# A four-layer conditional residual network on one Trainium2 core: five weight slots, split LoRA builds, four banks for the last down products

## What was changed

There are five raw slots in place of four, and six own L3 slots in place of eight, so that the memory stays about the same; batches 6 to 15 of L3 now use raw slots.

The LoRA builds use split products. ScalarE's `lora_scale` writes the high part `lora_hi` directly, at the old places. VectorE makes the low part in 16 new operations `lora_low(b)`: one per step of group 2 (batches 0 to 3), two per step of group 3 (batches 4 to 11), two each in units 0 and 1 (12 to 15). As is split once, the high part on ScalarE ahead of group 1, the low part on GpSimd after the routing. `lora_build` waits for the low parts.

L3's down products go through four banks in place of two, so that of batch b waits for the output of batch b - 4.

```diff
-    W3_SLOTS = 8
+    W3_SLOTS = 6
-    RAW_SLOTS, SPLIT_SLOTS, DN_SLOTS, X_SLOTS, PROD_SLOTS = 4, 3, 3, 3, 3
+    RAW_SLOTS, SPLIT_SLOTS, DN_SLOTS, X_SLOTS, PROD_SLOTS = 5, 3, 3, 3, 3
...
-        lora_bs = sb("lora_bs", [P, B, P])
+        lora_a_hi, lora_a_lo = sb("lora_a_hi", [P, P], F32R), sb("lora_a_lo", [P, P], F32R)
+        lora_hi, lora_lo = sb("lora_hi", [P, B, P], F32R), sb("lora_lo", [P, B, P], F32R)
...
             w_lo(2, 3)
             place()
+            pool.wait_ge(lora_a_hi_done, 1)
+            pool.tensor_tensor(lora_a_lo[:], l2_raw[:, 1, :], lora_a_hi[:].bitcast(F32),
+                               ALU.subtract).then_inc(lora_a_lo_done, 1)
...
-                pe.wait_ge(lora_bs_done, (g + 1) * BG)
-                pe.matmul(bank_of(BUILD_UNIT[g]), l2_raw[:, 1, :],
-                          lora_bs[:, g * BG:(g + 1) * BG, :].rearrange("p b o -> p (b o)"),
-                          start=True, stop=True).then_inc(l2_w_done, 1)
+                pe.wait_ge(lora_a_lo_done, 1)
+                pe.wait_ge(lora_lo_done, (g + 1) * BG)
+                bs = slice(g * BG, (g + 1) * BG)
+                split3(bank_of(BUILD_UNIT[g]), lora_a_hi[:], lora_a_lo[:],
+                       lora_hi[:, bs, :].rearrange("p b o -> p (b o)"), lora_lo[:, bs, :].rearrange("p b o -> p (b o)"),
+                       True, True).then_inc(l2_w_done, 1)
...
-                if b < 2:
+                if b < BG:
                     pe.wait_ge(x3_done, b + 1)
                 else:
-                    pe.wait_ge(out_done, b - 1)
+                    pe.wait_ge(out_done, b - BG + 1)
                 for c in range(NC3):
                     pe.wait_ge(hid3_done, b * NC3 + c + 1)
-                    mm = pe.matmul(yy[:, b % 2, 0:S], w[:, col + 2 * H3 + c * P:col + 2 * H3 + (c + 1) * P], hid3[:, b % BG, c * S:(c + 1) * S],
+                    mm = pe.matmul(yy[:, b % BG, 0:S], w[:, col + 2 * H3 + c * P:col + 2 * H3 + (c + 1) * P], hid3[:, b % BG, c * S:(c + 1) * S],
...
             def lora_scale(b):
-                act.activation(lora_bs[:, bass.ds(b, 1), :].rearrange("p a n -> p (a n)"), l2_raw[:, 2, :], ACT.Copy,
-                               scale=cond_rep2[:, bass.ds(b, 1)]).then_inc(lora_bs_done, 1)
+                act.activation(lora_hi[:, bass.ds(b, 1), :].rearrange("p a n -> p (a n)"), l2_raw[:, 2, :], ACT.Copy,
+                               scale=cond_rep2[:, bass.ds(b, 1)]).then_inc(lora_hi_done, 1)
...
             act.wait_ge(setup_dve, 2)
+            act.activation(lora_a_hi[:], l2_raw[:, 1, :], ACT.Copy).then_inc(lora_a_hi_done, 1)
...
+            def lora_low(b):
+                dve.wait_ge(lora_hi_done, b + 1)
+                dve.scalar_tensor_tensor(out=lora_lo[:, b, :], in0=l2_raw[:, 2, :], scalar=cond_rep2[:, b:b + 1],
+                                         in1=lora_hi[:, b, :].bitcast(F32), op0=ALU.mult,
+                                         op1=ALU.subtract).then_inc(lora_lo_done, 1)
...
+                    if g == 2:
+                        lora_low(c)
+                    if g == 3:
+                        lora_low(NC + 2 * c)
+                        lora_low(NC + 2 * c + 1)
                     if not first and c == 2:
                         shared_y(g - 1)
...
+                if u < 2:
+                    lora_low(B - 4 + 2 * u)
+                    lora_low(B - 4 + 2 * u + 1)
...
-                dve.scalar_tensor_tensor(out=x3T[:, c], in0=yy[:, j % 2, 0:S], scalar=bias3(b, 2 * NC3),
+                dve.scalar_tensor_tensor(out=x3T[:, c], in0=yy[:, j, 0:S], scalar=bias3(b, 2 * NC3),
```

More of the change, by code:

```diff
@@ L207, in cond_resid_kernel @@
         ex_gelu_done, ex_prod_done, x2_done = sem("ex_gelu_done"), sem("ex_prod_done"), sem("x2_done")
-        lora_bs_done, l2_w_done, l2_w_ready, l2_x_done, x3_done = (
-            sem("lora_bs_done"), sem("l2_w_done"), sem("l2_w_ready"), sem("l2_x_done"), sem("x3_done"))
+        lora_a_hi_done, lora_a_lo_done = sem("lora_a_hi_done"), sem("lora_a_lo_done")
+        lora_hi_done, lora_lo_done, l2_w_done, l2_w_ready, l2_x_done, x3_done = (
+            sem("lora_hi_done"), sem("lora_lo_done"), sem("l2_w_done"), sem("l2_w_ready"), sem("l2_x_done"), sem("x3_done"))
         w3_in = [sem(f"w3_in{b}") for b in range(B)]
@@ L1047, in _ @@
             shared_group(0, True)
+            dve.wait_ge(l2_in, 16)
+            dve.wait_ge(setup_dve, 2)
             shared_group(1, False, routing=True)
```

## What the kernel has to compute

```python
x = x + L0(x)  # einsum('bnt,bot->bno', x, einsum('bg,got->bot', cond, weight * mask)) + bias
x = x + L1(x)  # top-2 of 8 experts per batch, plus a shared expert;
               # each: (gelu(x @ gate) * (x @ up)) @ down, inner size 512
x = x + L2(x)  # x @ W_base.T + b_base + 2 * sum_e cond[b, e] * (x @ As[e].T) @ Bs[e].T, rank 16
x = x + L3(x)  # expert argmax(cond[b]): (silu(x @ Wu.T + bu) * (x @ Wg.T + bg)) @ Wd.T + bd, inner size 256
```

## Baseline

| | before |
|---|---|
| median of 3 runs | 156.54 us (156.24 to 157.49) |
| the profiled execution, as a run | 155.65 us |
| its span | 153.8 us |
| PE busy | 148.7 us (97%) |
| VectorE busy | 105.2 us (68%) |
| ScalarE busy | 93.6 us (61%) |
| GpSimd busy | 56.5 us (37%) |

### Profiler output for the unedited kernel

How to read it: one execution, slowest core, us unless ns; L and a number is a source line. 1 busy time by engine, 2 the same in 40 slices (tenths; PEclk the granted TensorE clock), 3 DMA queues, 4 the chain that set the end, 5 groups by cost and what they waited for, 6 DMA issues and landing times.

```text
span 153.8 us, 3660 instructions
## 1 busy us (share of the span) xinstructions
PE 148.7 (97%) x1082; PEld 137.9 (90%) x1082; DVE 105.2 (68%) x234; ACT 93.6 (61%) x197; POOL 56.5 (37%) x86
## 2 busy tenths in 40 slices
PE   7999999999999998989999999999999999999993
PEld 7998878687889997979989999998999989999992
DVE  3899989958684574746647657757677558666663
ACT  3456586666687759478568766847996511544440
POOL 7087800000003757487357636816983000000000
PEclk9999999999999999999999999999999999999999
DMA  4980000006985078877688487687799999920122
GB/s 125 272 287 0 4 2 0 0 0 209 338 288 159 2 245 258 300 243 226 217 280 251 142 274 231 226 259 251 252 327 318 320 349 340 360 113 34 68 69 71
DMA packets 16035, 29.65 MB, mean 193 GB/s; under 512 B 1552, under 2 KB 10256, under 8 KB 16016
## 3 DMA queue, kind: packets, MB, share of 16 engines
q1 hardware_dynamic: 15696, 29.34, 57.8%
q10 hardware_dynamic: 320, 0.08, 0.2%
HBM read 24.69 MB, written 1.05 MB: 167 GB/s over the span
## 4 chain that ended last, share of the span: by engine, by line
PE 90%; DMA 3%; DVE 2%; issue 2%; ACT 1%; SPq 0%; DVEq 0%; ACTq 0%
PE gu L429 12%; PE gu L430 11%; PE gu L431 11%; PE gu L577 8%; PE yy L429 6%; PE yy L430 6%; PE yy L431 6%; PE yy L621 5%; PE gu L674 5%; PE gu L682 4%; PE yy L696 4%; DMA raw<-skw_dram 3%; PE gu L446 3%; PE yy L460 3%; PE yy L640 2%; PE yy L437 2%
## 5 line engine op out<-in xcount | busy, mean ns | idle before, releaser
L407 POOL TENSOR_TENSOR split_lo<-raw,split_hi 128x512 fp32r<-128x512 f32 x24 | 28.6, 1190 | 52.3 <-ACT split_hi L784 52.0
L429 PE MATMUL gu<-xd,split_hi 128*128 128x256 f32 x96 | 28.3, 295 | 1.1 <-issue 1.1
L1080 DVE TENSOR_TENSOR yy<-gelu_s,gu 128x512 f32<-128x512 f32 x24 | 16.7, 696 | 15.9 <-PE gu L431 10.4
L430 PE MATMUL gu<-xd,split_hi 128*128 128x256 f32 x96 | 27.1, 282 | 0.0
L431 PE MATMUL gu<-xd,split_lo 128*128 128x256 f32 x96 | 27.1, 282 | 0.0
L793 ACT ACTIVATE gelu_s<-gu 128x512 f32<-128x512 f32 x32 | 19.1, 595 | 7.8 <-PE gu L431 4.1
L784 ACT ACTIVATE split_hi<-raw 128x512 fp32r<-128x512 f32 x24 | 15.1, 628 | 10.3 <-DMA raw<-skw_dram 10.3
L429 PEld LDWEIGHTS gu<-xd,split_hi 128*128 128x128 f32 x96 | 18.3, 191 | 2.8 <-issue 2.8
L430 PEld LDWEIGHTS gu<-xd,split_hi 128*128 128x128 f32 x96 | 18.3, 191 | 0.3 <-issue 0.2
L431 PEld LDWEIGHTS gu<-xd,split_lo 128*128 128x128 f32 x96 | 18.3, 191 | 0.0
L414 POOL TENSOR_TENSOR dn_lo<-raw,dn_hi 128x256 fp32r<-128x256 f32 x24 | 16.5, 687 | 2.3 <-ACT dn_hi L801 2.1
(11 more groups left out here) (155 smaller groups left out, 327.5 us busy)
## 6 DMA issues: line engine op xcount, KB each, us to landing
raw<-skw_dram SPq DMA_DIRECT2D x20, 768.0 KB, 4.9
w<-w_dram SPq DMA_DIRECT2D x8, 386.5 KB, 5.1
raw<-w_dram SPq DMA_DIRECT2D x8, 386.5 KB, 4.6
xd<-x_hl SPq DMA_DIRECT2D x24, 128.0 KB, 3.5
xT<-xT_dram SPq DMA_DIRECT2D x4, 256.0 KB, 4.6
outT_dram<-x3T SPq DMA_DIRECT2D x3, 256.0 KB, 2.5
w<-w_dram SPq DMA_DIRECT2D x4, 128.0 KB, 2.5
xs<-xT SPq DMA_DIRECT2D x8, 64.0 KB, 4.1
```

The source lines that it names most:

```text
L407: pool.tensor_tensor(split_lo[:, t % SPLIT_SLOTS, :], raw[:, i % RAW_SLOTS, h * I:(h + 1) * I], split_hi[:, t % SPLIT_SLOTS, :].bitcast(F3 ...
L429: pe.matmul(out, w_hi, m_hi, start=start, stop=False)
L430: pe.matmul(out, w_hi, m_lo, start=False, stop=False)
L1080: dve.tensor_tensor(out, gelu_s[:, u % 2, :], gu[:, 2 + u % 2, :], ALU.mult).then_inc(ex_prod_done, 1)
```

## Measured

New time over old: 0.9796, so faster.

The changed kernel takes 153.46 us (median of 10 runs, 152.89 to 153.99), against 156.7 us (10 runs, 155.64 to 158.03) for the kernel before: ratio 0.9796, 95% interval 0.9761 to 0.9831. The forecast was 153.4. The next sections show that its sum came out for reasons that differ in part: one term was worth more than stated, two were worth nothing, and one cost was missed. That the two numbers agree to a tenth of a microsecond is luck.

A forecast was written before the change was run, and what follows sets the result against it. The prediction took PE to bound the expert stage, busy 78.57 of 80 us. Slots 2.35, builds 0.53, banks 0.3, less 0.1 for added work, made 3.1 us off the median 156.54: 153.4, range 152.6 to 155.5.

The forecast's parts named there:

- Five raw slots: Unit stage: earlier expert weight loads remove four PE stops, 2.35 us in all; bounds 2.35 and nothing.
- rival 1: Unit stage: token waits or full DMA engines keep weights as late as before; 155.8 us, chance 0.16.
- this 0.9: Whole kernel: the median of the runs, 156.54 us, lay 0.9 above the profiled run, 155.65; the change came off the median.
- Builds: LoRA builds on PE: 0.70 us in place of 0.86, three saving 0.48, the fourth 0.05; sum 0.53.
- Four banks: End of L3: last down product starts 0.31 us sooner, output and store follow; 0.3 taken, bounds nothing and 0.31.
- The ScalarE copy ahead of group 1: Ahead of group 1: one added 128x128 copy of 0.39 us; 0.1 taken as cost, bounds 0 and 0.39.
- So zero for PE: Group 3: in the step with shared_y VectorE's product 15 comes up to 0.5 us later, costing PE nothing.
- The cover of two us: Group 3: the double buffer gives about 2 us before PE needs VectorE's product; without it 0.5 is paid.
- one of the signs that the prediction set itself: Start of the unit stage: unit 0's first product should come within 0.2 us of its old time.
- The rule on the shared port: Units 0 and 1: new VectorE subtractions and GpSimd splits wait for each other; the sum stays as it is.
- 2: Rival: added work surfaces ahead of group 1 and in units 0 and 1, 1.75 us for 0.1; 155.1 us, chance 0.12.
- 3: Rival: VectorE bounds group 3 if each new operation costs over 0.53 us; 158.8 us at 1.2 each, chance 0.05.

The follow-up runs named there:

- e2: The kernel before with five raw slots and six own L3 slots and nothing else: 153.63 us, ratio 0.9775.
- e7: The changed kernel with each of the eight low parts of group 3 computed three times: 155.57 us, ratio 0.9926 to the kernel before.
- e10: The changed kernel itself, unaltered, run again beside a version with two repairs: 153.18 us, ratio 0.9775 to the kernel before.

## Review

### Why the prediction came out, point by point

**Five raw slots: right in mechanism, too small in size.** Item 4's weights were issued at 47.80 (forecast near 47), every wait for raw weights vanished, and none of PE's stops in the unit stage is left. The step that failed is the size of the term: "I take all 2.35 us" was one execution's stops. Undoing the slots costs 3.6 us (157.06 to 153.46), and even the nearest ends of the two ratios' intervals, 0.9996 and 0.9831, lie 2.6 us apart. Adding them alone gives 0.9775, 3.5 us, but the interval of those four runs, 2.1 to 4.9, has 2.35 in it. The reason given against rival 1, that the three late loads show "little spread" from issue to use, was wrong too: landings reach from 4.1 to 7.8 us over all the profiles, and that spread is what four slots pay for. The profiled execution lay 0.9 us under its own median; the forecast carried this 0.9 over as an offset, where it should have asked whether the terms themselves were small in that execution. They were: outside the unit stage its time was that of the other profiles with four slots.

**Builds: right for three, nothing for the fourth.** 0.71 us in place of 0.86, forecast 0.70. The fourth was given 0.05; from its start to the first L3 product the profiles show 4.44 us before and 4.46 after.

**Four banks: the gap closed, the gain did not arrive.** PE and VectorE won 0.38 us, more than the 0.31 forecast. The sentence that failed is that the output "and its store follow": the large store's issue did not move against the down products, and the last one, issued closer behind it, landed later. The last two stores were known from the kernel, and the prediction still booked 0.3 without asking how they share the queue.

**The added work.** The ScalarE copy ahead of group 1 cost nothing: groups 0 to 2 took 25.53 and 25.48 us. I had taken 0.1. The new operations took 0.35 recorded, as their nearest row said, and units 0 and 1 did not delay PE. The statement "So zero for PE" was argued for group 3 and not checked for group 2, where the third step was already crowded: 0.24 us lost. The cover of two us that I named is that of the product; the low part, one place behind it in VectorE's queue, had far less. So one of the signs that the prediction set itself failed: unit 0's first product, to come within 0.2 us of its old time, came at 45.94 instead of 45.27, of which 0.48 us is the chance of the start and 0.24 the stop.

**The rule on the shared port.** One of the new operations, at 48.89 us, took 0.77 instead of 0.35, while GpSimd's split ran from 48.23 to 49.52, as the timelines of VectorE and GpSimd show:

```profile
48.89 0.77 DVE L1027 SCALAR_TENSOR_TENSOR lora_lo<-l_raw,cond_rep,lora_hi 128x128 fp32r<-128x128 f32 x1
```

```profile
48.23 1.29 POOL L412 TENSOR_TENSOR split_lo<-raw,split_hi 128x512 fp32r<-128x512 f32 x1 [26.74 <-ACT split_hi L792]
```

This agrees with the Trainium skill ("SBUF — State Buffer", section "SBUF: two separate sides"), by which the one that starts first holds the port for its whole instruction and the other is blocked: the operation began 0.66 us after the split and ended at 49.66, 0.14 behind it. It cost VectorE 0.4 us where it had idle time, and PE nothing.

**The sum.** Forecast 3.1, measured as medians 3.2. By the runs' account it is about 3.6 for the slots, 0.45 for three builds, 0.24 lost in group 3, nothing for the banks: 3.8, with some 0.6 that the intervals of these ratios (0.3 to 0.9% to either side) leave open. The forecast came near the median because a slot term that was too small stood beside a gain that did not arrive and a cost that was left out.

**Rivals.** 1 falls by e2: neither token copies nor busy DMA engines kept the wait alive. 2 came true in a small part and elsewhere, in group 2. 3 did not occur; e7 lost about what its sum gives for the tripled work.

### What to carry to other kernels

A stop that comes from loads landing late is worth its mean over executions, not what one profile shows: look at the spread of landing times and of the runs before sizing a prefetch slot, and expect the spread to shrink with the gain. When work is added to an engine that has room on average, check the most crowded single step, and the last operation in it that someone waits for. When the last computation ends sooner, look at the store issued just ahead of the last one; cutting it may be what brings the gain home.

### What was not expected of the hardware

Loads of the same 768 KB took from 4.1 to 7.8 us to land in these profiles. A store of 64 KB took 1.6 us to land when issued 0.83 us behind one of 192 KB, 2.1 us when 0.45 behind, and 1.8 (median of two) with smaller ones ahead. The 32 matmuls of L0 at the start took 4.42 us in one execution of the changed kernel (e10) and 5.24 in another. Their turns are 0.213 us at first and 0.112 later, and the moment of the step differs: 5.25 us in the first, 6.96 in the second. The first record of the granted clock in each trace, at its full level of 2.4 GHz, begins 0.1 us before that, at 5.15 and 6.85, while PE had been busy since 1.1 us. Before it no clock is recorded; that it was at the lower level there fits the longer turns and isn't shown.
